# Reordered weight bound, W_in transposes and value units in an attention and feed-forward kernel

### What does this kernel compute?

```python
x = x + xattn(layernorm(x), ctx, ctx)       # Wq, Wk, Wv, Wo, biases
x = x + ffn(layernorm(x))                   # W_in 256x1024, W_out 1024x256

# xattn: q, k, v = projections; k and v padded to 2048
c = qf.real * kf.real + 1j * -(qf.imag * kf.imag)      # of the rffts along the tokens
mean = mean(irfft(c), over heads and channels)
weights, delay = top_k(mean, 15); w = softmax(weights)
out = sum_k w[k] * roll(v, -delay[k]); out @ Wo + bo

# ffn: W_in 8 bits per column, W_out 8 bits per row, x and hidden 16 bits per tensor
hidden = gelu(q16(x) @ q8(W_in) + b_in)
out = q16(hidden) @ q8(W_out) + b_out
```

### What does the change do?

The Gramian's two halves come ahead of the transpose WG1 of the weights' bound, its spread WG2 moves behind value unit 5, and VectorE's operations on both move accordingly. W_in's transposes WB move from behind EE to behind the last mixing product; ScalarE copies half 0 and VectorE half 1, where ScalarE had copied both. Value unit 15 moves from between the mixing products to behind units 13 and 14. ScalarE's warm-up of the Sqrt table moves from ahead of the turns' copies to behind the second of them.

```diff
--- before.py
+++ after.py
@@ -209,7 +209,7 @@
                  "xh_a xh_d qt_ready wqk_ready qc_ready ucol_ready bb_ready cb_ready ss1_ready ss2_ready wini_ready win_ready woui_ready woutq_ready wvo_ready bvo_ready bvb_ready gram_a gram_d ab_ready own_ready "
                  "mean_ready shift_ready wide_zero cand_ready v16_ready ex_ready eq_ready zr_ready rz_ready pre_ready wn_ready "
                  "vh_ready mix_a mix_d os_a os_d tr_a x2_ready sd_ready "
-                 "var_ready rs_ready y_a y_d yt_ready am_ready sc1_ready winq_ready "
+                 "var_ready rs_ready y_a y_d yt_ready am_ready sc1_ready winq_a winq_d "
                  "wom_ready wg_ready gf_ready rf_ready yu_a yu_d yhi_p yrho_ready yq_ready h_ready hm_ready hsc_ready "
                  "yq_scale hi_p hi_a n_a n_d lo_d of_a o_d o_p o_last out_done ct_ready ones_ready pool_chain iv_a x2_p y_p xt_a identb_ready").split()
         S = {n: sem(n) for n in names}
@@ -222,10 +222,10 @@
         order += [("KP", i) for i in range(4)] + [("XD", i) for i in range(4)] + [("KP", 4), ("KP", 5)]
         order += [("XD", i) for i in range(4, 8)] + [("CB", 0), ("WVO", 0), ("BVO", 0), ("KP", 6), ("KP", 7)]
         order += [("VP", i) for i in range(4)]
-        order += [("WG1", 0), ("GR", 0), ("WG2", 0), ("GR", 1), ("UU", 0), ("VP", 4), ("UU", 1), ("IN", 0), ("VP", 5), ("IN", 1)]
+        order += [("GR", 0), ("GR", 1), ("WG1", 0), ("UU", 0), ("VP", 4), ("UU", 1), ("IN", 0), ("VP", 5), ("WG2", 0), ("IN", 1)]
         order += [("VP", 6), ("ME", 0), ("TM", 0), ("SH", 0), ("VP", 7), ("VP", 8), ("BC", 0)]
-        order += [("VP", 9), ("VP", 10), ("EQ", 0), ("VP", 11), ("VP", 12), ("EE", 0), ("WB", 0), ("WB", 1), ("VP", 13), ("VP", 14)]
-        order += [("OO", i) for i in range(4)] + [("VP", 15)] + [("OO", i) for i in range(4, 8)] + [("TR", 0), ("TR", 1)]
+        order += [("VP", 9), ("VP", 10), ("EQ", 0), ("VP", 11), ("VP", 12), ("EE", 0), ("VP", 13), ("VP", 14), ("VP", 15)]
+        order += [("OO", i) for i in range(8)] + [("WB", 0), ("WB", 1), ("TR", 0), ("TR", 1)]
         for i in range(6):
             order += [("IV", i), ("TR", i + 2)]
         order += [("IV", 6), ("IV", 7), ("HT", 1)] + [("HT", 3)] * (1 - len(order) % 2)
@@ -253,7 +253,7 @@
             "SH": lambda i: [(S["shift_ready"], 1)],
             "WG1": lambda i: [(S["wg_ready"], 1)],
             "WG2": lambda i: [(S["gf_ready"], 1)],
-            "WB": lambda i: [(S["winq_ready"], i + 1)],
+            "WB": lambda i: [(S["winq_d" if i else "winq_a"], 1)],
             "TM": lambda i: [(S["cand_ready"], 1)],
             "BC": lambda i: [(S["v16_ready"], 1)],
             "EQ": lambda i: [(S["pre_ready"], 1)],
@@ -547,13 +547,11 @@
                 for j in range(NJ):
                     ins_ = a.mul(kernel_rows(j, lag), spectrum_rows(j, lag), rz[32 * j:32 * j + 32])
             ins_.then_inc(S["mix_a"], 1)
-            for i in range(2):
-                filled(act, "WB", i)
-                a.copy(winq[:, i, :], bank("WB", i).bitcast(f16)).then_inc(S["winq_ready"], 1)
             for i in range(0, 8, 2):
                 filled(act, "OO", i)
                 a.copy(spectrum(0, i // 2), bank("OO", i).rearrange("p (s b r) -> p b s r", b=NB, r=2)).then_inc(S["os_a"], 1)
-            a.activation(warm[:, 0:1], one, ACT.Sqrt)
+            filled(act, "WB", 0)
+            a.copy(winq[:, 0, :], bank("WB", 0).bitcast(f16)).then_inc(S["winq_a"], 1)
 
             def transposed(*units):
                 for i in units:
@@ -579,7 +577,10 @@
                 filled(act, "IV", POOL_SUMS[n])
                 a.copy(scr[:, n, 0:512], bank("IV", POOL_SUMS[n])).then_inc(S["iv_a"], 1)
 
-            for i in range(6):
+            turned(0)
+            turned(1)
+            a.activation(warm[:, 0:1], one, ACT.Sqrt)
+            for i in range(2, 6):
                 turned(i)
             taken(0)
             turned(6)
@@ -742,7 +743,7 @@
             dve.wait_ge(S["vh_ready"], 1)
             v.scalar_tensor_tensor(out=xh[:, 0:256], in0=rowv[:, 0:D], scalar=tb("BO"), in1=xh[:, 0:256],
                                    op0=ALU.mult, op1=ALU.add).then_inc(S["vh_ready"], 1)
-            vproj(1, 2, 3)
+            vproj(1)
 
             def gram_rows(i):
                 filled(dve, "GR", i)
@@ -767,21 +768,22 @@
                                      tb("G", NS)[:, 8 * h:8 * h + 8].unsqueeze(2).to_broadcast([NS, 8, NM]), ALU.mult))
                 v.tensor_reduce(ins[:, h, :], o.rearrange("s (g c) -> s c g", g=8), AX.X, ALU.add).then_inc(S["own_ready"], 1)
 
+            gram_rows(0)
+            vproj(2, 3)
+            gram_rows(1)
             filled(dve, "WG1", 0)
             v.reduce_max(a1, bank("WG1", 0)[0:1, 0:128], AX.X).then_inc(S["wg_ready"], 1)
-            gram_rows(0)
-            filled(dve, "WG2", 0)
-            link(v.tensor_copy(wg, bank("WG2", 0)[:, 0:1]))
-            link(v.reciprocal(rwg, wg))
-            v.tensor_scalar(sc2, wg, 1.0 / (32768.0 * 127.0), None, ALU.mult)
-            v.tensor_scalar(gf, wom, rwg, 32768.0, ALU.mult, ALU.mult).then_inc(S["gf_ready"], 1)
-            gram_rows(1)
             powers(0)
             vproj(4)
             powers(1)
             owned(0)
             owned(1)
             vproj(5)
+            filled(dve, "WG2", 0)
+            link(v.tensor_copy(wg, bank("WG2", 0)[:, 0:1]))
+            link(v.reciprocal(rwg, wg))
+            v.tensor_scalar(sc2, wg, 1.0 / (32768.0 * 127.0), None, ALU.mult)
+            v.tensor_scalar(gf, wom, rwg, 32768.0, ALU.mult, ALU.mult).then_inc(S["gf_ready"], 1)
             filled(dve, "ME", 0)
             v.tensor_scalar(mean, bank("ME", 0)[:, 0:NB], cshift, None, ALU.add).then_inc(S["mean_ready"], 1)
             vproj(6)
@@ -844,6 +846,8 @@
                 filled(dve, "OO", i)
                 v.tensor_copy(spectrum(1, i // 2), bank("OO", i).rearrange("p (s b r) -> p b s r", b=NB, r=2)).then_inc(S["os_d"], 1)
 
+            filled(dve, "WB", 1)
+            v.tensor_copy(winq[:, 1, :], bank("WB", 1).bitcast(f16)).then_inc(S["winq_d"], 1)
             y3 = yn.rearrange("p (b d) -> p b d", b=NB)
 
             def residual(i):
@@ -1100,14 +1104,11 @@
                                         gram[j:j + 64, 8 * i + m, :], start=True, stop=True)
                 done(last)
 
+            gramian(0)
+            gramian(1)
             pe.wait_ge(S["wom_ready"], 1)
             o = take_bank(pe, "WG1", 0)
             done(t.transpose(o[0:1, 0:128], wg, tb("I")))
-            gramian(0)
-            pe.wait_ge(S["wg_ready"], 1)
-            o = take_bank(pe, "WG2", 0)
-            done(t.matmul(o[:, 0:1], ones[0:1, :], a1, start=True, stop=True))
-            gramian(1)
             pe.wait_ge(S["ld_turn"], 16)
             second_step(0)
             vproj(4)
@@ -1120,6 +1121,9 @@
 
             sum_bins(0)
             vproj(5)
+            pe.wait_ge(S["wg_ready"], 1)
+            o = take_bank(pe, "WG2", 0)
+            done(t.matmul(o[:, 0:1], ones[0:1, :], a1, start=True, stop=True))
             sum_bins(1)
             vproj(6)
             pe.wait_ge(S["own_ready"], 2)
@@ -1151,14 +1155,7 @@
                     last = t.matmul(o[:, 384 - 128 * x:512 - 128 * x], wide[:, part, 128 * x:128 * x + 128], tb(kernel_),
                                     start=(part == 0 and x == 0), stop=(part == 1 and x == 3))
             done(last)
-            pe.wait_ge(S["identb_ready"], 1)
-            pe.wait_ge(S["win_ready"], 1)
-            for h in range(2):
-                o = take_bank(pe, "WB", h).bitcast(f16)
-                for f in range(8):
-                    last = t.transpose(o[:, 128 * f:128 * f + 128], winq_t[:, f, 128 * h:128 * h + 128], identb[:])
-                done(last)
-            vproj(13, 14)
+            vproj(13, 14, 15)
 
             def attend(*units):
                 for i in units:
@@ -1185,9 +1182,14 @@
                 pe.wait_ge(S["tr_a"], i + 1)
                 done(t.matmul(take_bank(pe, "IV", i), tb("FT"), ct[:, 512 * i:512 * i + 512], start=True, stop=True))
 
-            attend(0, 1, 2, 3)
-            vproj(15)
-            attend(4, 5, 6, 7)
+            attend(0, 1, 2, 3, 4, 5, 6, 7)
+            pe.wait_ge(S["identb_ready"], 1)
+            pe.wait_ge(S["win_ready"], 1)
+            for h in range(2):
+                o = take_bank(pe, "WB", h).bitcast(f16)
+                for f in range(8):
+                    last = t.transpose(o[:, 128 * f:128 * f + 128], winq_t[:, f, 128 * h:128 * h + 128], identb[:])
+                done(last)
             pe.wait_ge(S["os_a"], 4)
             pe.wait_ge(S["os_d"], 4)
             turn(0)
@@ -1230,7 +1232,8 @@
 
             transpose_y(0, 1, 2, 3)
             keep_clock(2, 14)
-            pe.wait_ge(S["winq_ready"], 2)
+            pe.wait_ge(S["winq_a"], 1)
+            pe.wait_ge(S["winq_d"], 1)
             hidden_high(0, 0)
             hidden_high(1, 0)
             transpose_y(4, 5, 6, 7)
```

### Where does the old version spend its time?

How to read it: one execution, slowest core, us unless ns; L and a number is a source line. 1 busy time by engine, 2 the same in 40 slices (tenths; PEclk the granted TensorE clock), 3 DMA queues, 4 the chain that set the end, 5 groups by cost and what they waited for, 6 DMA issues and landing times.

```text
span 161.1 us, 2865 instructions
## 1 busy us (share of the span) xinstructions
PE 149.8 (93%) x1096; PEld 109.6 (68%) x1096; DVE 119.9 (74%) x263; ACT 90.9 (56%) x135; POOL 50.5 (31%) x64
## 2 busy tenths in 40 slices
PE   7899999999979999989799996899999999999990
PEld 5799458695768577979666674344444588888970
DVE  0104878745899978963369999869998969999961
ACT  3246326642015002392635659979999949999410
POOL 8000400006794000000002538089999910000002
PEclk9999999999999999999999999999999999999999
DMA  5999999200000000000000000000000000003307
GB/s 159 271 291 401 418 414 418 107 4 0 0 0 4 0 4 0 2 0 0 4 0 2 0 0 0 4 0 0 2 0 4 0 0 0 4 0 130 131 6 258
DMA packets 4253, 12.23 MB, mean 76 GB/s; under 512 B 608, under 2 KB 1120, under 8 KB 3728
## 3 DMA queue, kind: packets, MB, share of 16 engines
q1 hardware_dynamic: 3808, 11.85, 20.4%
q10 hardware_dynamic: 432, 0.20, 0.5%
HBM read 9.95 MB, written 2.10 MB: 75 GB/s over the span
## 4 chain that ended last, share of the span: by engine, by line
PE 73%; DVE 14%; DMA 4%; ACT 3%; issue 2%; POOLq 1%; POOL 1%; SPq 0%; DVEq 0%; ACTq 0%
PE ps L1260 17%; PE ps L1227 9%; PE ps L1028 9%; PE ps L1221 6%; PE ps L1172 5%; PE ps L1040 5%; DMA arena<-ctx_in_dram 4%; PE ps L994 4%; PE ps L1049 3%; PE ps L1186 3%; PE ps L1089 3%; DVE sm L873 2%; DVE sm L857 2%; ACT arena L548 2%; PE ps L1181 2%
## 5 line engine op out<-in xcount | busy, mean ns | idle before, releaser
L1260 PE MATMUL ps<-woutq,arena 128*128 128x256 f16 x256 | 28.3, 273 | 0.0
L1260 PEld LDWEIGHTS ps<-woutq,arena 128*128 128x128 f16 x256 | 25.1, 98 | 3.1
L611 ACT ACTIVATE arena<-ps,colv,sm 128x1024 f32<-128x1024 f32 (+1 forms) x19 | 19.2, 1080 | 1.4 <-PE ps L1227 1.2
L950 DVE SCALAR_TENSOR_TENSOR arena<-scr,sm,arena 128x1024 f16<-128x1024 int16 x16 | 19.6, 1280 | 0.4 <-ACT scr L645 0.4
L1227 PE MATMUL ps<-arena,winq 128*128 128x512 f16 x64 | 18.2, 380 | 0.3 <-DVE arena L909 0.3
L1221 PE MATMUL ps<-arena,winq 128*128 128x512 f16 x64 | 18.2, 379 | 0.0
L637 ACT ACTIVATE scr<-arena,sm 128x1024 int16<-128x1024 f32 x15 | 16.0, 1136 | 0.0
L1049 PE MATMUL ps<-wvo,arena 128*128 128x256 f32 x64 | 15.9, 389 | 0.0
L925 DVE TENSOR_REDUCE sm<-arena 128x1 f32<-128x1024 f32 x13 | 14.9, 1208 | 0.6 <-ACT arena L611 0.6
L1028 PE MATMUL ps<-arena,wqk 128*128 128x512 f32 x32 | 14.3, 595 | 0.0
L1049 PEld LDWEIGHTS ps<-wvo,arena 128*128 128x128 f32 x64 | 11.5, 190 | 2.8 <-issue 1.6
(11 more groups left out here) (197 smaller groups left out, 273.0 us busy)
## 6 DMA issues: line engine op xcount, KB each, us to landing
arena<-x_dram SPq DMA_DIRECT2D x4, 512.0 KB, 10.7
out_dram<-arena SPq DMA_DIRECT2D x7, 256.0 KB, 2.0
arena<-ctx_in_dram SPq DMA_DIRECT2D x3, 448.0 KB, 7.7
tabs<-tabr_dram SPq DMA_DIRECT2D x1, 1328.5 KB, 16.2
arena<-winT_dram SPq DMA_DIRECT2D x1, 1024.0 KB, 18.2
arena<-wout_dram SPq DMA_DIRECT2D x1, 1024.0 KB, 19.6
arena<-turn_dram SPq DMA_DIRECT2D x1, 1024.0 KB, 20.3
arena<-ctx_in_dram SPq DMA_DIRECT2D x2, 224.0 KB, 3.3
```

The source lines that it names most:

```text
L611: a.activation(H[:, f, t0:t0 + 512 * count], ps[:, b0:b0 + count, :].rearrange("p n c -> p (n c)"), ACT.Gelu, bias=colv[:, 6 + f:7 + f], s ...
L950: v.scalar_tensor_tensor(out=low_piece(n), in0=n16[:, n % 8, :], scalar=rf[:, f:f + 1], in1=piece(Hhi, n), op0=ALU.mult, op1=ALU.subtract) ...
L1260: last = t.matmul(o[:, 256 * (k % 2):256 * (k % 2) + 256], part[:, f, t0:t0 + 128] if part is Hhi else part[:, f % 4, t0:t0 + 128], woutq[ ...
```

### What were the times without the change?

| | us |
|---|---|
| median of 3 runs | 162.74 |
| lowest and highest | 162.01, 163.16 |
| the profiled execution | 162.86 |
| its span | 161.1 |
| TensorE matmul busy | 149.8 (93%) |
| VectorE busy | 119.9 (74%) |
| ScalarE busy | 90.9 (56%) |
| GpSimd busy | 50.5 (31%) |

### Faster or slower?

New time over old: 0.9849, so faster.

| | before | after |
|---|---|---|
| median, us | 162.63 (4 runs) | 160.23 (4 runs) |
| lowest and highest | 162.01, 163.16 | 159.64, 160.26 |
| span of the profiled execution | 161.1 | 158.5 |

The ratio is 0.9849 with an interval of 0.982 to 0.9878. The kernel became 2.4 us faster, or 1.5%, where 1.5 us had been forecast with a range that began at 160.6 us.

The account below looks back on a forecast made before the run. One chain through TensorE, VectorE and ScalarE, with TensorE idle in two places (1.22 and 0.83 us). Front 1.0 + unit 15 0.86 - handover 0.2 = 1.6 us, taken as 1.5 us: 161.2 us, range 160.6 to 162.2 us.

Parts of the forecast that it names:

- The front's gain: Gramian starts at 44.1 instead of 45.6 us, second step about 1.5 us ahead; EE ends 1.0 us sooner.
- The queue that the prediction described: Front, TensorE: second bin sum queues behind value unit 5 and the bound's spread, keeping 1.0 to 1.1 us of the lead.
- The handover in the middle: After the mixing products: transposes of about 0.95 us replace a 0.83 us wait before the first turn; 0.2 us lost.
- the drain of 0.7 us: Behind the mixing products: 0.7 us set beside the 0.83 us wait, against the transposes' 0.95 us, for 0.2 us lost.
- The 0.1 us taken off for handovers: Whole change: a little lost in handovers, so the summed gain of 1.6 us was taken as 1.5 us.
- Unit 15: Middle: units 13 to 15 (2.9 us) fit behind the 3.00 us scaling, so 0.86 us between the products goes.
- the table load: ScalarE, behind the second turn's copy: 1.28 us; third turn needed about 0.3 us after ScalarE is free again.
- VectorE's bound operations: Front: four small operations, about 0.7 us, fall into VectorE's 0.77 us wait for the means' product.
- the way to a slower kernel: VectorE eats the Gramian's lead; winq copy and table load enter the turns: 164.4 us. Slower by over 1%: chance 0.05.

### Why was the prediction wrong, and where it was right?

**The cause of the gain.** TensorE takes its work in the order of the program, and in two places the kernel before had an item in that order which the next step did not need. At the front the transpose of the weights' bound stood ahead of the Gramian and waited 1.22 us for VectorE; the Gramian's own inputs had been complete since 41.45 us, when VectorE wrote the last of them. With the Gramian first, the stretch from the value units to the means' product fell from 15.95 to 14.52 us, and with this part of the change alone the kernel took 161.22 us against 162.45 us. With only the spread moved, and the transpose left ahead of the Gramian with its wait, it took 162.34 us against 162.26 us: it is the transpose's place that counts. In the middle one value unit of 0.86 us stood between the mixing products; put behind its two neighbours it runs while ScalarE and VectorE scale the mixing blocks for 3.0 us. With that unit alone moved the kernel took 161.8 us against 162.45 us. The whole change took 160.23 us against 162.63 us.

In the Trainium skill, the page "PSUM — Partial Sum Buffer", section "Engine vs sequencer instructions", says that TensorE's matmuls start and complete in program order. The trace agrees: the Gramian's first product started 0.20 us behind the transpose's, 1.4 us after the value units had ended, with its inputs long there.

**The front's gain was mis-sized: 1.0 us forecast, 1.43 us measured.** This is the step that failed most. The prediction said that the second step would be 1.5 us ahead and that the second bin sum, queued behind value unit 5 and the moved spread, would start near 53.6 us and keep 1.0 to 1.1 us of it. Set on the clock of the kernel before (0.29 us added to the rows of after), the second step was 1.74 us ahead (48.13 against 49.87 us), and the second bin sum started at 52.95 + 0.29 = 53.24 us. The miss has three parts:

- 0.24 us: the prediction gave the second step the Gramian's own lead and counted neither the spread's product, gone from between the Gramian's halves, nor the transpose, now behind them. With the spread alone moved the second step stood 3.88 us behind the Gramian's start instead of 4.34 us, a gain of 0.46 us; the transpose costs 0.20 us in its new place (47.64 to 47.84 us).
- 0.12 us: 53.6 us lies 1.49 us behind the start of value unit 5, if that unit too is put 1.5 us ahead of its 53.61 us of before; measured were 1.37 us (51.58 to 52.95 us). The prediction doesn't say how it came to 53.6 us. The busy times of the unit and the spread (1.13 and 0.38 us) add up to 1.51 us, while the distances of their starts are 1.06 and 0.31 us, so busy times taken as distances would explain it.
- 0.07 us: before, the second bin sum started at 54.67 us, and 54.67 - 53.6 = 1.07 us was entered as 1.0 us.

The queue that the prediction described is real: it took 1.74 - 1.43 = 0.3 us of the lead, and not 0.4 to 0.5 us.

**The handover in the middle was mis-sized: 0.2 us lost forecast, none measured.** The prediction set 0.95 us of transposes against a wait of 0.83 us; these two figures give 0.12 us, and how the drain of 0.7 us makes 0.2 us of it the prediction doesn't say. The first turn starts 0.83 us behind the mixing products in both kernels (79.21 - 78.38 and 76.63 - 75.80 us). The transposes do take 0.99 us from their start to the turn's, but they start at 75.64 us, 0.16 us ahead of the end of the last product, and VectorE's last spectrum copy, which the turn needs as well, ends only at 76.53 us. Before, ScalarE's copy of the first turn began 1.49 us behind the last mixing product; after, 1.50 us. In the chain of waits, which goes back from the last instruction to what released each step, this stretch now runs over the first half's transposes (0.46 us) and ScalarE's copy of that half (1.01 us), which goes over into the turn's copy without a wait. So the place is free, but with nothing to spare: with both halves copied by ScalarE the turn's copy came at 2.41 us and the kernel took 160.99 us against 160.23 us. The halving of the copies is what makes this place free.

The 0.1 us taken off for handovers was not lost either. Together the misses are 0.43 + 0.2 + 0.1 us, which is nearly all of the difference between the forecast's 1.5 us and the 2.3 us of the two stretches.

**Unit 15 was right.** 0.86 us were forecast and 0.87 us measured (8.25 to 7.38 us for the mixing products). But the prediction gave the transposes' move a part in it: the units would fit "where W_in's transposes stood". With the transposes left there and unit 15 alone moved, the products ended 10.68 us behind the delays' spectrum (EE) instead of 10.59 us, and the kernel took 161.8 us; with the transposes alone moved, their copies halved and the table load in its new place, it took 162.48 us against 162.45 us. Making room bought 0.1 us: 3.2 us lie between EE and the first product, and the transposes (0.89 us) and the three units (2.65 us) need 3.5 us there. Most of the 0.3 us of overhang came back: the 64 products ended 7.14 us behind the units that they followed directly, and took 7.38 us where they started out of a wait.

**VectorE's bound operations and the table load were right.** The four operations fell into VectorE's wait for the means' product: they ran from 54.99 to 55.65 us, and the means came at 55.83 us. The table load ran from 78.39 to 79.67 us behind the second turn's copy; the third turn was copied at 79.79 us and its inverse product started at 80.79 us, with 0.4 us to spare. So the way to a slower kernel that the prediction named, VectorE eating up the Gramian's lead and ScalarE's copy and table load lengthening the turns, did not come about.

**What stays open.** The profiled spans differ by 2.6 us and the medians by 2.4 us; 0.3 us of the spans' difference is a start that varies from run to run. The front alone gained 1.2 us and the middle alone (unit 15 and the transposes, 161.67 us) 0.8 us by their medians, 2.0 us together. The rows give 2.3 us, and the intervals of the times are too wide to tell the two apart.

### What carries over to other kernels?

On an engine that works through one fixed list, look for an item that waits for another engine while the item behind it has its inputs: putting it later gives the wait back. Moving work out of one wait into another gives nothing by itself; what counts is whether the stretch it left was the one that ended last. And add up pipelined products by the distances of their starts, not by their busy times: here a group of products that followed another directly began 0.07 to 0.17 us before that one had ended.

### What did the hardware show that was not expected?

VectorE copied its half of W_in's transposes (1024 elements of f16 per partition, from PSUM) in the time of 512 elements of f32, while ScalarE took 1.01 us for the same half. From the timeline of the kernel after:

```profile
75.64 1.06 PE L1191 MATMUL ps<-identb,scr 128*128 128x128 f16 x16
75.84 0.69 DVE L847 COPY arena<-ps 128x512 f32<-128x512 f32 x1 [1.10 <-PE ps L1169]
76.28 1.01 ACT L554 COPY winq<-ps 128x1024 f16<-128x1024 f16 x1 [0.75 <-PE ps L1191]
...
76.63 1.06 PE L1178 MATMUL ps<-tabs,arena 128*128 128x128 f32 x8
76.73 0.69 DVE L850 COPY winq<-ps 128x1024 f16<-128x1024 f16 x1 [0.20 <-PE ps L1191]
```

In the Trainium skill, the page "VectorE: DVE Perf Modes", section "Why PSUM operands drop a tier", says that a PSUM operand leaves a copy at most the packed mode of two elements per cycle, and one element per cycle for f32. The two equal times of 0.69 us agree.

A VectorE operation on 8 elements per partition took 1.23 us in the kernel before. From its timeline:

```profile
48.34 1.89 POOL L403 CAST woutq<-scr 128x2048 f16<-128x2048 int16 x1
...
49.02 1.23 DVE L777 TENSOR_SCALAR sm<-sm 128x8 f32<-128x8 f32 x1
```

It ended at 50.25 us, with GpSimd's cast (50.23 us). The same holds in the three variants that leave the bound's operations where they were: the operation took 1.22 or 1.23 us and ended 0.03 us behind the cast. In the four kernels with the operations in their new place, where GpSimd was idle, it took 0.22 us (in the kernel after at 55.43 us). Its neighbours on one element each (0.15 to 0.17 us) were not held while the same cast ran. That the cast holds it fits all eight traces but is not shown, as no run moved the cast. It cost nothing before: the chain of waits runs over TensorE's products there.
